# Eight layers on one core: 32 expert tiles taken from an early list, block ends made of semaphores alone, fillers moved, two gathered sums on VectorE

**Profile.** The page is one execution under the profiler, slowest core; times in us unless marked ns, Lnnn a source line. Parts: engine busy times, 40 slices in busy tenths (PEclk is TensorE's granted clock), DMA queues, the critical chain, the costliest instruction groups (busy, mean ns, idle before and its releaser), DMA issues. The chain is left out here.

```text
span 1837.5 us, 38625 instructions
## 1 busy us (share of the span) xinstructions
PE 1710.9 (93%) x12050; PEld 1324.9 (72%) x12094; DVE 1142.0 (62%) x3372; ACT 976.0 (53%) x2775; POOL 921.6 (50%) x1096
## 2 busy tenths in 40 slices
PE   7999589989889999999999999999978999989997
PEld 4787368858646777777777777768857888847775
DVE  4787636627746666766676666457874453327775
ACT  3777235524425656665665666457851455427761
POOL 2366645534445565565556555234774344466610
PEclk9999699999999999999999999999998999999999
DMA  4233355555120000000000000022434344332101
GB/s 158 83 113 104 132 165 172 173 172 188 50 102 1 2 1 1 1 2 1 1 1 1 1 1 1 1 79 90 154 117 171 102 125 131 105 129 91 42 7 47
DMA packets 74550, 138.48 MB, mean 75 GB/s; under 512 B 11568, under 2 KB 56880, under 8 KB 71920
## 3 DMA queue, kind: packets, MB, share of 16 engines
q1 hardware_dynamic: 59472, 95.22, 16.3%
q0 software_dynamic: 13728, 39.60, 6.4%
q10 hardware_dynamic: 1152, 1.18, 0.2%
HBM read 85.14 MB, written 50.82 MB: 74 GB/s over the span
## 5 line engine op out<-in xcount | busy, mean ns | idle before, releaser
L1320 POOL TENSOR_TENSOR L1f_rn<-L1f_ss,L1f_root_c 128x8 f32<-128x8 f32 x64 | 105.9, 1655 | 201.5 <-DVE L1f_ss L1626 200.0
L1453 PE MATMUL L1f_psQ<-L1f_xT,arena 128*128 128x128 f32 x1408 | 167.7, 275 | 0.9 <-ACT L1f_xT L1534 0.9
L1453 PEld LDWEIGHTS L1f_psQ<-L1f_xT,arena 128*128 128x128 f32 x1408 | 164.8, 192 | 2.8 <-ACT L1f_xT L1534 1.1
L1927 POOL DMA_INDIRECT outs_L2f<-L2f_tiles_ys,L2f_tiles_spot x79 | 75.6, 957 | 122.8 <-ACT L2f_tiles_ys L2070 122.8
L1335 POOL TENSOR_TENSOR L1f_rot<-L1f_qn,L1f_sinT 128x512 f32<-128x512 f32 x64 | 113.2, 1790 | 28.8 <-DVE L1f_qn L1642 28.8
L1552 ACT ACTIVATE L1f_sg<-L1f_psQ,vec1f 128x128 f32<-128x128 f32 x192 | 63.4, 364 | 118.7 <-PE L1f_psQ L1453 117.9
L1380 PE MATMUL L1f_psQ<-arena,L1f_hT 128*128 128x512 f32 x256 | 118.4, 605 | 0.6 <-ACT L1f_hT L1541 0.6
L1672 DVE SCALAR_TENSOR_TENSOR L1f_hid<-L1f_psQ,vec1f,L1f_sg 128x128 f32<-128x128 f32 x192 | 61.4, 346 | 78.2 <-ACT L1f_sg L1552 77.1
L1927 POOL DMA_INDIRECT outs_L0f<-L0f_tiles_ys,L0f_tiles_spot x79 | 76.0, 962 | 65.5 <-ACT L0f_tiles_ys L2070 64.9
L1465 PE MATMUL L1f_psB<-arena,L1f_hid 128*128 128x256 f32 (+1 forms) x384 | 99.7, 388 | 0.0
L1325 POOL TENSOR_TENSOR L1f_pr<-L1f_pr,L1f_rs 128x512 f32<-128x512 f32 x64 | 95.7, 1515 | 6.8 <-DVE L1f_rs L1636 6.8
(11 more groups left out here) (512 smaller groups left out, 4700.4 us busy)
## 6 DMA issues: line engine op xcount, KB each, us to landing
L0f_tiles_xs<-rows_L0f SPq DMA_DIRECT2D x79, 144.0 KB, 2.3
L2f_tiles_xs<-rows_L2f SPq DMA_DIRECT2D x79, 144.0 KB, 2.2
arena<-in_w_L2f SPq DMA_DIRECT2D x8, 1120.0 KB
arena<-in_w_L1f SPq DMA_DIRECT2D x8, 1088.0 KB, 7.6
L1x_got<-outs_L0f SPq DMA_DIRECT2D x16, 512.0 KB, 3.7
L3x_got<-outs_L2f SPq DMA_DIRECT2D x16, 512.0 KB, 3.5
arena<-in_w_L0f SPq DMA_DIRECT2D x8, 768.0 KB, 4.9
rows_L2f<-zero SPq DMA_DIRECT2D x31, 144.0 KB
```

The source lines that it names most:

```text
L1320: nc.gpsimd.tensor_tensor(rn[:, s.p, h], ss[:, s.p, h], root_c[:, 0:LH], ALU.pow).then_inc(s_rn, 1)
L1453: mm = nc.tensor.matmul(out, w, xT[:, k], start=(k == 0), stop=(k == KC - 1), skip_group_check=True)
L1927: nc.gpsimd.indirect_dma_start(r.outs, bass.IndirectOffsetOnAxis(spot[:, t % YR:t % YR + 1], 0), ys[:, t % YR], None).then_inc(r.s_out[t % ...
```

**Timings so far.**

- time, median of 3 runs: 1834.75 us (1834.42 to 1836.43)
- profiled execution, its own time: 1839.33 us
- its span: 1837.5 us
- mean granted clock of PE: 0.979
- PE busy: 1710.9 us (93%)
- DVE, ACT, POOL busy: 1142.0, 976.0, 921.6 us

**Computes.**

```python
x = x + tanh(g_xattn[0]) * L0_xattn(layernorm(x), ctx, ctx, mask)   # 16 heads
x = x + tanh(g_ffn[0])   * L0_ffn(layernorm(x))                     # 16 experts, top 4
x = x + tanh(g_xattn[1]) * L1_xattn(layernorm(x), ctx, ctx)         # 1 head, 2-layer MLP
x = x + tanh(g_ffn[1])   * L1_ffn(layernorm(x))                     # 2 local-attention layers
x = x + tanh(g_xattn[2]) * L2_xattn(layernorm(x), ctx)              # 16 heads
x = x + tanh(g_ffn[2])   * L2_ffn(layernorm(x))                     # shared expert + 16, top 4
x = x + tanh(g_xattn[3]) * L3_xattn(layernorm(x), ctx, ctx)         # 16 heads
x = x + tanh(g_ffn[3])   * L3_ffn(layernorm(x))                     # Fourier filter
```

**Change tried.** Four things change. **Blocks:** all blocks are made with `no_gpsimd_drain=True`; POOL then has no drain instruction at a block's end and joins the barrier by semaphores alone. **List of ready tiles:** after the first 12 sequences are placed, DVE lists the first 32 tiles that are already full (20 chained operations on `s_list` and a cast), PE transposes the list within L0x, and L0f takes its tiles 0 to 31 from `ready_table`. The chain for the other 47 tiles is cut into pieces between tiles 1 and 12, its table is made at tile 14, and SP waits for it and for all sends only at tile 32. POOL sends sequences 12 and 13 first and 14 and 15 one DMA every third tile; SP writes the 16 zero blocks and loads the next weights between its tile loads. L2f keeps its order. **Fillers:** 10 before `turn_out` of the last sequence and 7 before the last three ranks in L0x and L2x, 3 at their end for 8; in L0f 8 at the start for 50 behind the table; in L2f none for 2; 14 for 46 at the end of both; 7 before the first two `values` of L1x and 5 before the last two, there with a wait for `s_x`; 11 for 46 at the start of L3x. **L3x:** the sums of sequences 0 and 1 (`SWIFT` = 2) go from POOL to DVE.

```diff
--- before.py
+++ after.py
@@ -70,7 +70,10 @@
...
 RING = 8
+SWIFT = 2
 LATE = NB - 4
+READY = 32
@@ -158,7 +161,7 @@
...
     def block(self):
-        return self.work.enter_context(self.nc.Block())
+        return self.work.enter_context(self.nc.Block(no_gpsimd_drain=True))
@@ -393,7 +399,7 @@
...
     pool.wait_ge(s_got, 16 * (s.n // 3) + 16)
     for j in range(TOPK):
-        after(pool, s_sum, TOPK * s.n + j)
+        after(pool, s_sum, TOPK * (s.n - SWIFT) + j)
         nc.gpsimd.tensor_tensor(c.X[:, s.n, :], got[:, j], c.X[:, s.n, :], ALU.add).then_inc(s_sum, 1)
@@ -413,6 +419,23 @@
...
+def whole_tiles(v, link, tiles, count, spare):
...
+    link(v.tensor_scalar(tiles, count, 1.0 / P, spare / P, ALU.mult, ALU.add))
+    link(v.tensor_scalar(tiles, tiles, rounder, None, ALU.add))
+    link(v.tensor_scalar(tiles, tiles, -rounder, None, ALU.add))
...
+def running_sum(v, link, a, run, run2):
...
+    for d in (1, 2, 4, 8):
+        link(v.tensor_copy(b[:, 0:d], a[:, 0:d]), wait=False)
+        link(v.tensor_tensor(b[:, d:E], a[:, d:E], a[:, 0:E - d], ALU.add))
+        a, b = b, (run2 if b is run else run)
@@ -504,7 +530,10 @@
...
             def get(s):
-                after(sp, s_sum, TOPK * (s.n - 2))
+                if 3 <= s.n < 3 + SWIFT:
+                    sp.wait_ge(s_sum0, TOPK * (s.n - 2))
+                if s.n >= 3 + SWIFT:
+                    sp.wait_ge(s_sum, TOPK * (s.n - 2 - SWIFT))
                 fetch(sp, gathered, s, got[:, s.n % 3], s_got[s.n % 3])
@@ -544,7 +573,8 @@
...
             def gather(s):
-                gather_in(nc, pool, c, s, got[:, s.n % 3], s_got[s.n % 3], s_sum)
+                if s.n >= SWIFT:
+                    gather_in(nc, pool, c, s, got[:, s.n % 3], s_got[s.n % 3], s_sum)
@@ -591,7 +621,7 @@
...
             def turn_in(s):
                 if s.n == 0:
-                    spin(nc, c, psA, 46 if gathered is not None else 6)
+                    spin(nc, c, psA, 11 if gathered is not None else 6)
                 pe.wait_ge(s_ln, s.n + 1)
@@ -660,6 +690,8 @@
...
             def turn_out(s):
+                if route is not None and s.n == NB - 1:
+                    spin(nc, c, psS[:, 3], 10)
                 pe.wait_ge(s_on, s.n + 1)
@@ -697,6 +729,8 @@
...
+                if s.n >= NB - 3:
+                    spin(nc, c, psS[:, 3], 7)
                 pe.wait_ge(s_sel, q + 1)
@@ -709,13 +743,21 @@
...
-            each_round([(scores, 0)] + [(logits, -4)] * (route is not None)
+            def ready_table(s):
+                if s.n == LATE - 1:
+                    pe.wait_ge(s_list, READY_LIST)
+                    pe.wait_ge(s_exp, 4 * NB)
+                    for i in range(2):
+                        mm = nc.tensor.transpose(psS[0:1, 0, i * P:(i + 1) * P], r.list[:, 2 + i:3 + i], c.ident)
+                    mm.then_inc(s_listed, 1)
...
+            each_round([(ready_table, -7)] * ready + [(scores, 0)] + [(logits, -4)] * (route is not None)
...
             if route is not None:
-                spin(nc, c, psS[:, 0], 8)
+                spin(nc, c, psS[:, 3], 3)
@@ -834,7 +876,13 @@
...
             def gather(s):
-                dve.wait_ge(s_sum, TOPK * s.n + TOPK)
+                if s.n < SWIFT:
+                    dve.wait_ge(s_got[s.n], 16)
+                    for j in range(TOPK):
+                        nc.vector.tensor_tensor(c.X[:, s.n, :], got[:, s.n, j], c.X[:, s.n, :], ALU.add).then_inc(s_sum0, 1)
+                        dve.wait_ge(s_sum0, TOPK * s.n + j + 1)
+                else:
+                    dve.wait_ge(s_sum, TOPK * (s.n - SWIFT) + TOPK)
@@ -889,6 +937,35 @@
...
+            def ready_counts(s):
+                if s.n == LATE - 1:
+                    listed(nc.vector.tensor_tensor(r.full[:, :], r.carry[:, (LASTS.index(s.n) + 1) % 2], c.consts[:, C_BASE:C_BASE + E],
+                                                   ALU.subtract))
+                    whole_tiles(nc.vector, listed, r.full[:, :], r.full[:, :], -(P - 1) / 2.0)
+                    running_sum(nc.vector, listed, r.full, r.other, r.reached)
...
+            def ready_rows(s):
...
+                    listed(nc.vector.tensor_scalar(below, r.reached[:, 0:E - 1], part, None, ALU.is_le))
...
+                    listed(nc.vector.scalar_tensor_tensor(r.list[:, 3:4], r.list[:, 0:1], float(REGION), r.list[:, 1:2],
+                                                          ALU.mult, ALU.add))
+                    assert listed.n == READY_LIST
...
+            def ready_table(s):
+                if s.n == LATE - 1:
+                    dve.wait_ge(s_listed, 1)
+                    nc.vector.tensor_copy(r.ready_table[:, :], psS[0:1, 0, 0:2 * P])
@@ -963,7 +1040,9 @@
...
+                       + [(soon(places), -5), (late(put_down), -4), (late(places), -4)] * (route is not None)
+                       + [(ready_rows, -6), (ready_table, -7)] * ready
+                       + [(late(shares), -4)] * (route is not None) + [(ready_counts, -5)] * ready,
@@ -1078,6 +1157,11 @@
...
             def values(s):
+                if s.n < 2:
+                    spin(nc, c, psO[:, 1], 7)
+                if s.n > NB - 3:
+                    pe.wait_ge(s_x, NB)
+                    spin(nc, c, psG, 5)
                 pe.wait_ge(s_pT, s.n + 1)
...
+READY_LIST = 4 + 8 + 8
 TABLE_ROUTE = 4 + 8 + 12 + 3
@@ -1872,12 +1957,17 @@
...
+    READ, REST = r.ready, TILES - r.ready
+    TABLE_AT, READ_ONE = 14, 3 if READ else 0
+    ALL_LINKS = TABLE_ROUTE + (READ_ONE + 6 if READ else 0)
@@ -1900,45 +1990,58 @@
...
-            empty(sp, range(E if shared else E // 2))
-            for load in loads:
-                load(sp)
+            if not READ:
+                empty(sp, range(E))
+                for load in loads:
+                    load(sp)
...
-            for ring in r.s_sent:
-                sp.wait_ge(ring, 64 * (NB // RING))
-            sp.wait_ge(r.s_empty, 16 * (SPARE + E))
-            sp.wait_ge(s_table, 1)
+            for i, ring in enumerate(r.s_sent):
+                after(sp, ring, 64 * len([n for n in range(LATE if READ else 0) if n % RING == i]))
             for t in range(TILES):
+                if t == READ:
+                    for ring in r.s_sent:
+                        sp.wait_ge(ring, 64 * (NB // RING))
+                    sp.wait_ge(r.s_empty, 16 * (SPARE + E))
+                    sp.wait_ge(s_table, 1)
                 after(sp, s_T, t - XR + 1)
                 after(sp, s_own, t - XR + 1)
-                row = nc.values_load(r.table[0:1, P + t:P + t + 1], engines=[sp.engine], min_val=0,
+                at_ = P + t - (READ if t >= READ else 0)
+                table = r.ready_table if t < READ else r.table
+                row = nc.values_load(table[0:1, at_:at_ + 1], engines=[sp.engine], min_val=0,
...
                 sp.dma_start(xs[:, t % XR], r.rows[bass.ds(row, P)]).then_inc(s_x[t % XR], 16)
+                if READ and XR <= t < XR + E:
+                    empty(sp, [t - XR])
+                if READ and t == XR + E:
+                    for load in loads:
+                        load(sp)
...
-            for n in range(LATE, NB):
+            for n in range(LATE, LATE + 2 if READ else NB):
                 send(nc, pool, r, n)
             for t in range(TILES):
                 pool.wait_ge(s_y, t + 1)
                 pool.wait_ge(s_spot, t + 1)
                 nc.gpsimd.indirect_dma_start(r.outs, bass.IndirectOffsetOnAxis(spot[:, t % YR:t % YR + 1], 0), ys[:, t % YR],
                                              None).then_inc(r.s_out[t % YR], 16)
+                if READ and t % 3 == 2 and t // 12 < NB - LATE - 2:
+                    send(nc, pool, r, LATE + 2 + t // 12, [t // 3 % TOPK])
             for i in range(YR):
...
-            spin(nc, c, psT[:, 1], 2 if shared else 0)
+            spin(nc, c, psT[:, 1], 0 if shared else 8)
...
+            def table(bank):
+                pe.wait_ge(s_tab, ALL_LINKS)
@@ -1968,7 +2071,7 @@
...
             def turn_in(t):
                 pe.wait_ge(s_x[t % XR], 16 * (t // XR) + 16)
-                if t == 0:
+                if t == (TABLE_AT + 2 if READ else 0):
                     pe.wait_ge(s_table, 1)
...
+                table, at_ = (r.ready_table, t) if t < READ else (r.table, t - READ)
+                cols[t] = nc.values_load(table[0:1, at_:at_ + 1], engines=[pe.engine], min_val=0, max_val=(E - 1) * r.unit,
...
-            if not shared:
-                table()
+            if not shared and not READ:
+                table(0)
...
-            if not shared:
-                spin(nc, c, psT[:, 1], 50)
             turn_in(0)
...
+                if READ and t == TABLE_AT:
+                    table(t % 2)
                 if t + 2 < TILES:
                     turn_in(t + 2)
-            spin(nc, c, psT[:, 0], 46)
+            spin(nc, c, psT[:, 0], 14)
...
-            if not shared:
-                empty(act, range(E // 2, E))
@@ -2082,54 +2184,84 @@
...
```

(34 more changed lines are left out.)

108 lines of the change are left out of this document (66 added, 42 removed).

**Outcome.** The kernel now needs 1.5% less time.

Before 1835.59 us (1834.42 to 1838.25, 4 runs), changed kernel 1808.16 us (1804.83 to 1813.79, 4 runs): ratio 0.9852, interval 0.9824 to 0.9879. The change is faster by 1.5%. The forecast was 1795 with a range up to 1807, so it promised 40 us where the medians show 27. The profiled execution took 1807.37 us, span 1805.5, 32.0 less than before.

What follows compares the result with a forecast made beforehand. It took PE's waits at phase barriers (POOL's drains), L0f's start and L3x's start as the bound. Six terms, 19.3 + 7.8 + 0.5 + 0.8 + 7.8 + 3.3 = 39.5 us off the 1834.75 median, gave 1795, range 1784 to 1807.

Steps and rivals of the forecast that it cites:

- The barrier at 218.4: End of L0x: without the drain but with list work and fillers, the barrier opens at 218.4, 1.2 us later than before.
- the first tile at 222.1: Start of L0f: first tile turned 3.7 us of fillers after the barrier, at 222.1 for 243.87, 21.8 us earlier.
- the 7.8 us at the end of L0f and of L2f: Barriers after both expert phases: without drain and with 14 fillers for 46, each opens 7.8 us earlier.
- that rival: Barriers: the drain stood for something real and POOL would not be ready until the old time; 1800 us, chance 0.08.
- the slower case: Early L0f tiles: POOL's DMA issue becomes the bound, losing about 40 us; 1839 at a mean issue of 2.3, chance 0.03.
- Term 4: From L2x to L2f: tail unchanged, two fillers fewer at half clock; gain 0.8 us (-2 to 3).
- term 1: L0x's tail and L0f's start: first tile 21.8 us earlier, less 2.5 carried by the tiles; gain 19.3 us (14 to 24).
- its own sign of being wrong: L0f: the prediction is wrong if a tile among the first 24 takes over 1.75 us on average.
- The early tiles pay for it: Early L0f tiles and tails: DVE lumps, sends, zeros and half-clock fillers cost their upper bounds; 1803 to 1812, chance 0.17.
- term 6: Start of L3x: sums of two sequences on DVE bring the first transpose earlier; gain 3.3 us (1.5 to 4.8).
- the rival that additions on DVE and POOL exclude each other: Start of L3x: the two engines' additions wait for each other, gain there only 1.4 us; total 1797, chance 0.05.
- term 3: L1x: fillers in PE's waits win back part of the low-clock stretch; gain 0.5 us (-1.5 to 3).

Runs made afterwards that it cites:

- e5: Kernel before with only POOL's drain removed from the blocks, its 46 end fillers kept: 1832.22 us, ratio 0.9977.
- e6: e5 with 14 end fillers for 46 in both expert phases: 1819.38 us, ratio 0.9913.
- e1: Changed kernel with the next attention's weights loaded behind tile 40 of L0f, not tile 22: 1805.19 us, ratio 0.9831.
- e12: Changed kernel with the next attention's weights in nine DMAs of 131 KB, one every fourth tile from 34: 1805.33 us, ratio 0.9832.
- e2: Changed kernel with eight output buffers (YR) for four: 1809.10 us, ratio 0.9853.
- e16: e14 with L1x's fillers back, and the 10 fillers ahead of the last turn_out in L0x and L2x back: 1800.85 us, ratio 0.9808.
- e10: e1 with the 16 zero writes moved from L0f to the start of L0x, for measurement only: 1805.37 us, ratio 0.9846.
- e15: e14 with L1x's fillers back and 46 fillers for 11 at the start of L3x: 1797.93 us, ratio 0.9787.
- e8: Changed kernel with SWIFT = 0 (POOL sums all L3x sequences) and without L1x's fillers: 1810.83 us, ratio 0.9865.
- e14: Changed kernel with weights in nine DMAs, owners in four parts, without the 10 and 7 tail fillers or L1x's fillers: 1796.53 us, ratio 0.9788.
- e18: e14 with 46 fillers for 11 at the start of L3x: 1794.31 us, ratio 0.9774.
- e19: e18 with eight output buffers: 1793.42 us, ratio 0.9764.
- e3: e1 with the 16 zero writes on ScalarE's queue at L0f's start, not between SyncE's tile loads: 1817.78 us, ratio 0.9901.
- e4: Changed kernel without the 10 and 7 tail fillers of L0x and L2x, 8 at their end for 3: 1803.45 us, ratio 0.9820.
- e7: Changed kernel with READY = 0, so no early list and L0f waits for all sends and the whole table: 1820.16 us, ratio 0.9915.

**Why the prediction was right and where it was wrong.**

**Right.** The barrier at 218.4 (218.7), the first tile at 222.1 (222.02), the 7.8 us at the end of L0f and of L2f (10.7 to 2.9 us behind the last output; L2f 221.5 for 230.4), and that no wait of POOL takes the drain's place: in e5 and e6 its first instruction follows the earlier barrier as closely as before, which rules out that rival. POOL's issue stayed at 0.96, and the slower case had no part in it.

**Right in part by luck.** The hits at 218.4 and 222.1 hold parts that were off. The ten fillers cost 1.3 to 1.4 us for 1.6, the three sevens about 1.5 for 0.5, and the same code ends L0x anywhere from 217.7 to 219.7, so that a hit to 0.3 us is no proof of the sum. From the barrier to the first tile it was 3.3 us and the rows' arrival, not 3.7 and the fillers. "the last other engine, DVE, was done at 214.8" misread the trace: PE was done at 215.8. With the drain alone gone, the barriers of L0x and L2x therefore open 1.6 and 1.1 us earlier (e5) and not 2.2. Term 4 gave 1.9 us for 0.8: 0.7 in L2x and 1.2 in L2f. The latter is not shown to come from the two fillers, since L2f is as short in e6, which keeps them.

**Wrong: "Off this go what the tiles now carry along ... Together 2.5, bounds 0 and 8".** From the first transpose to the last output it is 147.46 us for 136.32, 11.1 more; term 1 is 10.7 for 19.3. By its own sign of being wrong, 1.75 us a tile over the first 24, the prediction failed too: 24 tiles lost 11.2 us to the pace of 1.63, which makes 2.1 a tile. The largest part is the sentence on SP: "the next phase's weights ahead of a load, covered by six buffers: 0.5 (0 to 2.5)". It cost 5.8 us in two profiles of the same code and 2.6 and 1.8 in two others. I had looked at one queue and at the buffers behind it. While the megabyte was under way, SP's queue took 67% of the DMA engines' time and POOL's 19%, the outputs landed after 6.9 us, and a ring of four at 1.63 us a tile has only 6.5; VectorE, which waits for the landing, holds up the gating behind it. e1 and e12 show the weights as the cause, e2 that the six load buffers do not cover them either (PE waited 3.9 us for rows). That it is the shared DMA engines that delay the outputs is inferred from these shares; no experiment separates them from the memory behind. Then the clock: behind the wait PE ran at a granted clock of 0.59, that is mostly at 1.2 GHz.

The second part are 3.4 us by output 15, where I had 1.5 for VectorE's lumps, 0.5 for the table's wait and nothing for the zeros. The lump of owners takes about 1 us of them (output 15 is late by 3.0 to 3.6 in five kernels without it and by 4.3 in e16, by 3.9 to 4.8 in five with it), the zeros about 1 by the one profile of e10, the ring of four about 1 by e2 (3.0). The three overlap, and what is left is not separated. In kind this is the rival "The early tiles pay for it", to which I had given 0.17 and 1803 to 1812; of its parts the lumps and SP's weights came, while L2x and L2f, its term 4, lost nothing.

**Wrong in size: term 6**, 2.1 us of phase length for 3.3. "with the issue their last is there 5.5 after the barrier": the third fetch was there at 7.5. The window of 350 GB/s that I used lies behind the start of the fetches; from the barrier to 1594.0, where the third was there, the mean was 255. In the trace of before no one needed the third so early, and no row showed its landing. So the first transpose came 2.8 us earlier, for 4.8 less 0.8. Behind it the phase is 0.7 longer, as the term had it; what the 46 fillers would have given in the new place, 1.4, shows only in e15. Of the rival that additions on DVE and POOL exclude each other the trace shows nothing, as they hardly overlapped (VectorE's end at 1594.20, POOL's begin at 1594.04); it stays untested.

**Wrong in sign: term 3.** L1x was 2.1 us shorter, but not by its fillers: in four profiles without them (e8, e14, e18, e19) it takes 119.6 to 120.5, in those with them 120.9 to 123.5. The clock explains most of the scatter. I took the granted clock in five stretches of 10 us, the first three and the last two of L1x, and counted those where it is 0.85 or less. With fillers L1x takes 120.9 to 122.4 us when there is none (the changed kernel, e3, e4, e7, e16), and 122.3 to 123.5 when there is one. Without them it takes 119.6 to 120.0 with one (e8, e14, e18), 120.5 with two (e19), and 122.7 to 123.3 with three (before, e5, e6). So the fillers may have held the clock, as the term said, but where one stretch is low in either they cost 2.3 us or more, and in e14 the second and third stretch have 1.00 without them. Why the clock falls in three stretches before, in e5 and in e6 and in one in e14 stays open.

**Wrong in the reading.** "I take the difference from the median" moved the forecast by 4.6 us. The profiled execution of before lay 3.7 us above the median of before, that of the changed kernel 0.8 below its own. The sum made against the former promised 39.5 us and the two profiles show 32.0; the medians show 27.4 and, in the second series, 28.9. So 7.5 us of the miss are the terms and the rest is the place of one execution within a scatter of 4 us, which a range around the median should have held. In the two profiles the six terms come to 32.4 us (10.7, 7.8, 2.1, 1.9, 7.8, 2.1); L1f, 0.9 shorter, and L3f, 1.3 longer, whose code is the same, make up the difference to 32.0.

**What to carry to other kernels.**

Work that is brought forward meets what is already under way: add up the DMA bytes of each stretch afterwards, not queue by queue, and split or move a bulk load that nobody waits for (nine DMAs of 131 KB between later tiles cost nothing that a profile shows, one of 1 MB 1.8 to 5.8 us). Ask of a ring of buffers how long its transfer may take before the ring is empty, and which in-order engine waits for it. A filler helps where its engine would be idle for long and dense work follows, as in L3x, even where it holds that work up by a few tenths of a us; it costs its length where the wait that it fills is short, as the ten in the tails; and where two things hold a barrier, price them together, since removing one shows the other. Before a small loss in one profile is given a cause, look how far the same code repeats in the other profiles.

**What was not expected of the hardware.**

An output of 128 rows, which lands after a median of 2.7 us, took 6.9 beside a load of 1 MB on another queue, and loads of 144 KB behind it on its own queue were delayed too (PE waited 3.9 us for one in e2). A stop of PE of 2.5 us inside dense work was followed by 8 us with a mean granted clock of 0.59. POOL's drain of 7.8 to 11.9 us could go without POOL starting any later behind the barrier (1.09 us with it and without). Forty-six fillers in front of L3x's first transpose held it up by 0.3 us and were worth 1.4 us of phase length.
